# Layer norm and routing of two mixture-of-experts parts merged into one stage on rows

### What does this kernel compute?

```python
x = x + gnn0(layernorm(x), adj)       # tanh(adj * adj), 350 strongest per row, relu(A @ h)
x = x + ffn0(layernorm(x))            # one shared expert and 2 of 8 routed ones, GELU, 128 -> 512 -> 128
x = x + gnn1(layernorm(x), adj)       # 8-head graph attention
x = x + ffn1(layernorm(x))            # 2 of 8 routed experts, SiLU gate, 128 -> 341 -> 128

def layernorm(x):                     # eps 1e-05
    m = mean(x, -1); v = var(x, -1)
    return (x - m) / sqrt(v + eps)

def ffn(x):                           # both parts, in outline
    probs = softmax(x @ Wr)           # 128 -> 8
    w, i = top_k(probs, 2)
    w = w / sum(w)                    # part 1 adds 1e-9 to the sum
    return sum_k w[k] * expert[i[k]](x)
```

### Which lines change?

`layer_norm` is no longer called ahead of the two `dispatch` stages. `dispatch` takes x itself: TensorE turns each tile of x into rows, ScalarE copies them to SBUF, VectorE takes mean and variance of each row (`bn_stats`, `bn_aggr`). The logits are computed from x with a router whose column means have been subtracted, and multiplied by 1/std afterwards. ScalarE writes the normalised rows with scale and bias after the exponential, and copies them to the second set. The shared expert turns its input back from these rows. The front weights are loaded at the end of the graph stage, the back ones after x in `dispatch`. Lines are left out where they are marked.

```diff
@@ filtered_graph, sync
                 run(CHUNKS - 1, 1, False)
+                ex.load_weights(sp)
                 for r in range(RING):
                     sp.wait_ge(edges_out[r], CHUNKS * UNITS // RING * 16)
@@ Experts
         self.whole = s.sbuf("whole", [P, self.count, self.words])
-        self.whole_in = s.sem("whole_in")
-        return [(self.whole[:, e, :], self.raw[e], self.whole_in) for e in range(self.count)]
+
+    def load_weights(self, sp):
+        for e in range(self.count):
+            sp.dma_start(self.whole[:, e, :], self.raw[e]).then_inc(self.whole_in, 16)
@@ dispatch, sync
+                if x_from is not None:
+                    for h in range(2):
+                        sp.dma_start(x[:, h * HALF:(h + 1) * HALF],
+                                     x_from[:, h * HALF:(h + 1) * HALF]).then_inc(x_in[h], 16)
                 for dst, src in ((wr[:, :], w_router), (ident[:, :], a["identity"]), (earlier[:, :], a["earlier"]),
...
+                if x_from is not None:
+                    ex.load_weights(sp)
@@ dispatch, tensor
                 pe.wait_ge(loaded, 6 * 16)
-                for t in range(TILES):
-                    last = nc.tensor.matmul(logit_ps[:, t, :], xn[:, t * P:(t + 1) * P], wr[:, :],
-                                            start=True, stop=True)
+                pe.wait_ge(ones_ready, 2)
+                nc.tensor.matmul(count_ps[:, 0, :], share[:, :], wr[:, :], start=True, stop=True).then_inc(wr_mean, 1)
+                for c in range(CHUNKS):
...
+                    if c >= 4:
+                        pe.wait_ge(copied, c - 3)
+                    for k in range(4):
+                        t = c * 4 + k
+                        last = nc.tensor.transpose(turn_ps[:, c % 4, k * P:(k + 1) * P], x[:, t * P:(t + 1) * P], ident[:, :])
+                    last.then_inc(turned, 1)
+                    pe.wait_ge(wr_ready, 1)
+                    for k in range(4):
+                        t = c * 4 + k
+                        last = nc.tensor.matmul(logit_ps[:, t, :], x[:, t * P:(t + 1) * P], wr_centred[:, :],
+                                                start=True, stop=True)
                 last.then_inc(logits, 1)
-                for c in range(TURNS):
...
@@ dispatch, scalar
+                if x_from is None:
+                    for e in range(STAGED):
+                        take_high(e)
+                        if e >= 2:
+                            take_tile(e - 2)
+                    for c in range(STAGED - 2, CHUNKS):
+                        take_tile(c)
+                    take_std()
+                    late = STAGED
+                else:
+                    for c in range(CHUNKS):
+                        take_tile(c)
+                    for e in range(3):
+                        take_high(e)
+                    take_std()
+                    for e in range(3, STAGED):
+                        take_high(e)
+                    late = STAGED
                 act.wait_ge(shifted, 1)
                 nc.scalar.activation(prob[:, :, :], prob[:, :, :], ACT.Exp).then_inc(powers, 1)
...
+                for c in range(CHUNKS):
+                    if late < ex.count:
+                        take_high(late)
+                        late += 1
+                    for t in range(c * 4, c * 4 + 4):
+                        nc.scalar.activation(rows[0][:, t, 0:P].bitcast(F32), x_tile[:, t, :], ACT.Identity,
+                                             bias=shift[:, t:t + 1], scale=rstd[:, t:t + 1]).then_inc(row0_ready, 1)
+                    act.wait_ge(row0_ready, c * 4 + 4)
+                    four = slice(c * 4, c * 4 + 4)
+                    nc.scalar.copy(rows[1][:, four, 0:P].bitcast(F32), rows[0][:, four, 0:P].bitcast(F32)).then_inc(row1_ready, 1)
@@ dispatch, vector
-                dve.wait_ge(logits, 1)
-                done(nc.vector.tensor_reduce(top[:, :], logit_ps[:, :, :], AX.X, ALU.max))
-                nc.vector.tensor_tensor(prob[:, :, :], logit_ps[:, :, :], wide(top), ALU.subtract).then_inc(shifted, 1)
                 dve.wait_ge(ranked, 1)
                 done(nc.vector.tensor_copy(rank[:, :, :], rank_i[:, :, :]))
+                dve.wait_ge(wr_mean, 1)
+                nc.vector.tensor_tensor(wr_centred[:, :], wr[:, :], count_ps[:, 0, :], ALU.subtract).then_inc(wr_ready, 1)
+                for c in range(CHUNKS + 1):
+                    if c < CHUNKS:
+                        dve.wait_ge(copied, c + 1)
+                        for k in range(4):
+                            last = nc.vector.bn_stats(stats[:, c * 4 + k, :], x_tile[:, c * 4 + k, :])
+                        last.then_inc(stats_ready, 1)
+                    if c:
+                        dve.wait_ge(stats_ready, c)
+                        for t in range(c * 4 - 4, c * 4):
+                            last = nc.vector.bn_aggr(moments[:, t, :], stats[:, t, :])
+                        last.then_inc(moments_ready, 1)
...
+                dve.wait_ge(logits, 1)
+                done(nc.vector.tensor_tensor(hit[:, :, :], logit_ps[:, :, :], wide(rstd), ALU.mult))
+                done(nc.vector.tensor_reduce(top[:, :], hit[:, :, :], AX.X, ALU.max))
+                nc.vector.tensor_tensor(prob[:, :, :], hit[:, :, :], wide(top), ALU.subtract).then_inc(shifted, 1)
@@ experts
+                        source = taken[:, r % ROWS_RING, k, 0:P] if r >= 0 else rows[0][:, q * TILES4 + k, 0:P]
+                        last = nc.tensor.transpose(xt_ps[:, k * P:(k + 1) * P], source.bitcast(F32), ident[:, :])
...
@@ network
-                layer_norm(nc, "norm1", x, xn, a["row_of"], ahead=ex0.stage_weights(st))
-                dispatch(nc, "route0", xn, a["w_router0"], a, None, ex0, rows, slot, expert_of)
+            dispatch(nc, "route0", x, tiles(xn), a["w_router0"], a, None, ex0, rows, slot, expert_of)
...
-            layer_norm(nc, "norm3", x, xn, a["row_of"], x_from=x3, ahead=ex1.stage_weights(st))
-            dispatch(nc, "route1", xn, a["w_router1"], a, 1e-9, ex1, rows, slot, expert_of,
-                     (x, x_tile))
+            ex1.stage_weights(st)
+            dispatch(nc, "route1", x, x_tile, a["w_router1"], a, 1e-9, ex1, rows, slot, expert_of, x3)
```

More of the change, by code:

```diff
@@ L185, in filtered_graph @@
 def filtered_graph(nc, x, xn, x_dram, adj_dram, w_proj, b_proj, w_gcn, b_gcn, absent_dram,
-                   adj_rows, identity_dram, edges_dram):
+                   adj_rows, identity_dram, edges_dram, counts, ex):
     UNIT = 4
@@ L206, in filtered_graph @@
         feat = s.sbuf("feat", [P, 2, W])
-        counts = s.sbuf("counts", [1, N])
         head_ps = s.psum("head_ps", [P, 4, W])
@@ L512, in stage_weights, with dispatch @@
         self.whole = s.sbuf("whole", [P, self.count, self.words])
-        self.whole_in = s.sem("whole_in")
-        return [(self.whole[:, e, :], self.raw[e], self.whole_in) for e in range(self.count)]
-def dispatch(nc, stage, xn, w_router, a, guard, ex, rows, slot, expert_of, x_rows=None):
+    def load_weights(self, sp):
+        for e in range(self.count):
+            sp.dma_start(self.whole[:, e, :], self.raw[e]).then_inc(self.whole_in, 16)
+def dispatch(nc, stage, x, x_tile, w_router, a, guard, ex, rows, slot, expert_of, x_from=None):
     E = 8
+    STATS = 6
+    STEPS_TO_SCAN = 23
     with Scope(nc, stage) as s:
-        wr = s.sbuf("wr", [P, E])
+        wr, wr_centred = s.sbuf("wr", [P, E]), s.sbuf("wr_centred", [P, E])
         ident = s.sbuf("ident", [P, P])
         earlier = s.sbuf("earlier", [P, P])
-        all_ones = s.sbuf("all_ones", [P, P])
+        all_ones, share = s.sbuf("all_ones", [P, P]), s.sbuf("share", [P, P])
         steps512, lower, block_no = (s.sbuf("steps512", [P, E, E]), s.sbuf("lower", [P, E, E]),
@@ L533, in dispatch @@
         parts = s.sbuf("parts", [P, STAGED, 2, ex.words], F32R)
+        stats, moments = s.sbuf("stats", [P, TILES, STATS]), s.sbuf("moments", [P, TILES, 2])
+        rstd, shift = s.sbuf("rstd", [P, TILES]), s.sbuf("shift", [P, TILES])
         rank = s.sbuf("rank", [P, TILES, E])
         rank_i = s.sbuf("rank_i", [P, TILES, E], I32)
-        prob, left, hit, pick1, pick2 = (s.sbuf(n, [P, TILES, E]) for n in ("prob", "left", "hit", "pick1", "pick2"))
+        prob, hit, pick1, pick2 = (s.sbuf(n, [P, TILES, E]) for n in ("prob", "hit", "pick1", "pick2"))
         top, total, best1, best2 = (s.sbuf(n, [P, TILES]) for n in ("top", "total", "best1", "best2"))
@@ L547, in dispatch @@
         count_ps = s.psum("count_ps", [P, 2, E])
-        loaded, ranked, numbered, logits, shifted, powers, step, turned, rows_ready = map(
-            s.sem, ("loaded", "ranked", "numbered", "logits", "shifted", "powers", "step", "turned",
-                    "rows_ready"))
+        x_in = [s.sem(f"x_in{h}") for h in range(2)]
+        loaded, ranked, numbered, logits, shifted, powers, step, turned = map(
```

(107 more changed lines are left out.)

### What does the profiler show before the change?

The page is one execution under the profiler, slowest core; times in us unless marked ns, Lnnn a source line. Parts: engine busy times, 40 slices in busy tenths (PEclk is TensorE's granted clock), DMA queues, the critical chain, the costliest instruction groups (busy, mean ns, idle before and its releaser), DMA issues. The chain is left out here.

```text
span 2263.1 us, 22136 instructions
## 1 busy us (share of the span) xinstructions
PE 1803.7 (80%) x7213; PEld 1010.0 (45%) x7213; DVE 1413.7 (62%) x2061; ACT 1268.8 (56%) x1527; POOL 360.7 (16%) x340
## 2 busy tenths in 40 slices
PE   7899995566994643999999999999999955407993
PEld 2433331555773221555555555555555521305772
DVE  2788883444663266776778677867696752305774
ACT  2344441455671167887878687878787822204451
POOL 0000000573562000000000000000000000572553
PEclk7999996588996666999999999999999986558997
DMA  5699972614664215200310031002201003514665
GB/s 213 222 319 314 315 250 89 261 52 140 212 223 134 78 77 175 78 19 28 103 43 24 1 104 46 29 19 75 70 33 38 1 23 125 230 53 131 215 212 163
DMA packets 136449, 279.26 MB, mean 123 GB/s; under 512 B 17114, under 2 KB 95578, under 8 KB 116762
## 3 DMA queue, kind: packets, MB, share of 16 engines
q1 hardware_dynamic: 126362, 257.36, 34.0%
q0 software_dynamic: 9984, 20.60, 2.7%
HBM read 209.66 MB, written 80.50 MB: 128 GB/s over the span
## 5 line engine op out<-in xcount | busy, mean ns | idle before, releaser
L1541 ACT ACTIVATE rows_picked<-rows_u,rows_big_gap 128x1024 fp8e4<-128x1024 f32 x640 | 691.2, 1139 | 121.5 <-PE rows_sel_ps L1487 103.1
L1487 PE MATMUL rows_sel_ps<-rows_picked,attn_vz 128*102 128x512 fp8e4 x2048 | 530.1, 380 | 28.0 <-DVE rows_sums L1594 22.4
L1650 DVE TENSOR_TENSOR rows_picked<-rows_picked,rows_edges 128x512 int32<-128x512 int32 x512 | 346.0, 685 | 110.3 <-ACT rows_picked L1541 99.2
L1582 DVE TENSOR_SCALAR rows_picked<-rows_u,attn_gap 128x1024 fp8e4<-128x1024 f32 x384 | 286.0, 745 | 130.6 <-PE rows_sel_ps L1487 128.4
L1487 PEld LDWEIGHTS rows_sel_ps<-rows_picked,attn_vz 128*102 128x102 bf16 x2048 | 256.4, 126 | 236.7 <-DVE rows_picked L1650 30.1
L1463 PE MATMUL rows_pair_ps<-rows_edges,attn_vz 128*102 128x512 fp8e4 x1024 | 300.7, 380 | 54.2 <-DMA rows_edges<-edge_bytes 54.2
L302 PE MATMUL graph_feat_ps<-graph_sim,graph_g 128*128 128x512 f32 x512 | 237.0, 606 | 11.1 <-ACT graph_sim L334 11.1
L616 POOL IOTA route_rank_i<- 128x256 int32 x2 | 0.9, 444 | 1512.4 <-issue 1120.0
L954 POOL DMA_INDIRECT sums<-ffn_y_rows,ffn_taken x184 | 193.4, 1051 | 187.4 <-DVE ffn_y_rows L993 144.1
L1463 PEld LDWEIGHTS rows_pair_ps<-rows_edges,attn_vz 128*102 128x102 bf16 x1024 | 130.2, 127 | 176.2 <-issue 101.6
L334 ACT ACTIVATE graph_sim<-graph_sim 128x2048 f32<-128x2048 f32 x64 | 122.3, 1911 | 150.1 <-DVE graph_sim L376 150.1
(11 more groups left out here) (201 smaller groups left out, 2068.8 us busy)
## 6 DMA issues: line engine op xcount, KB each, us to landing
graph_adj<-adj SPq DMA_DIRECT2D x64, 1024.0 KB, 8.0
ffn_wts<-ffn_pack SPq DMA_DIRECT2D x23, 1066.0 KB, 5.5
ffn_wts<-ffn_pack SPq DMA_DIRECT2D x23, 1024.0 KB, 5.0
edge_bytes<-graph_edges SPq DMA_DIRECT2D x64, 256.0 KB, 8.2
rows_edges<-edge_bytes SPq DMA_DIRECT2D x64, 256.0 KB, 3.3
rows_u<-u_rows SPq DMA_DIRECT2D x16, 1024.0 KB, 4.5
ffn_slots<-spare_rows SPq DMA_DIRECT2D x2, 5980.0 KB, 23.2
ffn_taken<-ffn_slots SPq DMA_DIRECT2D x46, 260.0 KB, 5.5
```

The lines of the kernel that those rows point to most:

```text
L1487: last = nc.tensor.matmul(sel_ps[0:2 * PART, i, hf, :], vz[:, j, g, i * 2 * PART:(i + 1) * 2 * PART], mask(picked[:, (n * TILES + j) % RIN ...
L1541: last = nc.scalar.activation(mask(picked[:, (n * TILES + j) % RING, i, :]), u[:, g % 2, i, :], ACT.Relu, bias=big_gap[:, j, h:h + 1], sca ...
L1582: nc.vector.tensor_scalar(mask(picked[:, (n * TILES + j) % RING, i, :]), u[:, g % 2, i, :], gap[:, j, h:h + 1], 2.0, ALU.is_lt, ALU.mult, ...
L1650: nc.vector.tensor_tensor(picked[:, (n * TILES + j) % RING, :, :], picked[:, (n * TILES + j) % RING, :, :], edges[:, j:j + 1, :].broadcast ...
```

### How long did it take before?

| what | value |
|---|---|
| time, median of 3 (lowest, highest) | 2265.66 us (2262.84, 2266.37) |
| profiled execution, its span | 2264.86 us, 2263.1 us |
| busy PE, DVE, ACT, POOL | 1803.7, 1413.7, 1268.8, 360.7 us |
| last store of edge bytes issued | 334.7 us |
| barrier after the edge check, start of the front norm | 353.4 us |
| DMA rate in 353 to 376 us (front weights in flight) | 207 GB/s |
| granted TensorE clock in 376 to 392, 396 to 411, 1922 to 1936 us | 0.50, 0.50, 0.50 |
| first matmul of the back norm | 1879.3 us |
| TensorE idle before the first routed job of the front (521.4 us) | 32.2 us |

### Did it help?

Run time went down by 1.8%.

The changed kernel took 2224.81 us, median of 4 runs (2222.42 to 2229.13), against 2265.7 us before: ratio 0.982, 95% interval 0.9801 to 0.9839. That is 40.9 us less; 2219 us were forecast, in a range of 2205 to 2238. The profiled execution is the slowest of the four, 2229.13 us, with a span of 2227.3 us.

A forecast was written before the change was run, and what follows sets the result against it. The serial path of norm, router, ranks and first scatter of rows was taken to bound both expert parts. Gains of 19 us in front and 28 in back gave 2265.7 - 47 = 2219 us, range 2205 to 2238.

The forecast's parts named there:

- The chances: Whole kernel: faster 0.93, same 0.03, slower 0.04.
- TensorE sets the pace and the statistics hide: Routing stage: TensorE turns and routes 32 tiles in 20 us; 64 statistics instructions at 0.2 to 0.3 us hide under that.
- The one way to slower that was named: Row statistics on VectorE: at 0.9 us per instruction, 58 us per part would end at about 2293 us.
- The front, 19 us: Front expert part: exponential 29 us sooner after stage start, 10 us given back to the weight load, gain 19.
- Why the store is late: Graph stage's end: weights, 4.7 MB, queued ahead of the count store, land at 351 to 358 us, costing 10 us.
- The back, 28 us forecast: Back expert part, input load to first scatter: scatter near 1932 instead of 1960.70, gain 28 us.
- about 23 as before: Back part, behind the scales and weight casts: the rest up to the scatter stays at about 23 us.
- fit beside: Routing stage: ScalarE's row writes, about 17 us, fit beside VectorE's 18 us of ranks.
- The shared expert's added turns: Shared expert: its added turns fall beside the scatter, where TensorE idles 32 us before the first routed job; no cost.
- The early weight load: Graph stage's end: front weights queued at about 335, ahead of the count store of 341.85; 10 us given back.

The follow-up runs named there:

- the four other runs: The changed kernel without GpSimd's subtractions (2221.43 us), count store issued before weights (2225.64), front weights on GpSimd's queue (2225.51), or loaded in the routing stage (2227.31).

### Why was the prediction right, and which terms missed?

**The main cause.** The kernel is 40.9 us faster because the separate norm stage, a serial path ahead of each routing stage (39.1 us in the front, 353.38 to 392.52), is gone from both expert parts, and what does its work now runs beside the routing matmuls. The path stayed the one that ends the kernel: from the back's first scatter to the end it is 302.4 us before and after. In the front the time from the stage's start to the exponential of the softmax fell from 58.2 to 27.5 us; in the back, from the input load to the exponential, from 63.8 to 38.5. With the back part alone changed the kernel took 2242.76 us, 21.8 less than the kernel before beside it, and the first scatter of rows came 19.1 us earlier in the front, while the back's stretch to its own lost 21.5 us, 40.6 together.

**The chances.** The forecast put 0.93 on faster and 0.03 on no change. The kernel is faster, clear of noise, but by 1.8 per cent; read with a margin of 2 per cent (2220.4 us) it counts as unchanged, and the forecast of 2219 us itself lay only 1.4 us beyond that margin. Read so, 0.93 was too high.

**TensorE sets the pace and the statistics hide: right.** The forecast took 20 us for turning and routing 32 tiles at the low clock, with 64 small statistics instructions beside it at a guess of 0.2 to 0.3 us. In the back TensorE went from 1867.83 to 1889.51, 21.7 us, at a granted clock of 0.50 (1.2 GHz). Four `bn_stats` took 0.87 us, four `bn_aggr` 0.36, so 0.31 per tile against 0.6 on TensorE. VectorE waited for ScalarE's tile copy before each group. The one way to slower that was named, 0.9 us for each of these, did not come.

**The front, 19 us: right in the sum, not in its terms.** To the exponential 29 us were forecast and 30.7 came. The store of the edge counts at the graph stage's end was to lose 10 us to the weight load; it lost 6.4 (8.5 us to the next step in place of 2.1). And the stretch from the exponential to the scatter, taken as unchanged at 21.3 us, took 25.2. The sum is 30.7 - 6.4 - 3.9 - 1.35 (the store itself was issued that much later in this execution) = 19.1 us. That it meets the 19 is in part luck: the store's delay was 3.6 us smaller than forecast and the stretch behind the exponential 3.9 longer, and these two misses cancel.

**Why the store is late: right, but with a wrong rate.** The forecast queued the weights ahead of the store, had them land at 351 to 358 us by a rate of 207 to 300 GB/s, and took 10 us of delay. The delay came and was 6.4 us. The 207 GB/s were a mean over 353 to 376 us of the kernel before, a stretch longer than the transfer. In the middle of it the rate was 411 GB/s (last column; the one ahead of it is the DMA engines' share), and from 370 us on nothing moved:

```profile
360.00:365.00 5.00, 5.00 (x11) 0.88 (x10) 1.69 (x3) 1.26 (x2) 0.00 (x0) 1.00 1.02 411
```

In the changed kernel the DMA engines moved over 400 GB/s from 341 to 349 us and nothing more from 351, and the next step began at 351.70. The store needn't share a queue with the weights for this: with the loads issued from GpSimd's queue the next step still began 10.1 us after the store's issue; with the loads moved to the routing stage, 2.1 us. So the weights in flight are the cause, on whichever of the two queues they were. The Trainium skill, "DMA: Bandwidth & Descriptors", section "Issuing engines are not separate DMA queues", says that DMAs from all issuing engines run on the same 16 DMA engines; the 10.1 us agree. Whether the store would wait less as other than a row of one partition wasn't tried.

**The back, 28 us forecast, 21.5 measured: two terms mis-sized.** From TensorE's end to the exponential 4 to 5 us were allowed; it took 7.8 us, 1889.51 to 1897.35. Three weight casts stand ahead of the square root, three more and a table load ahead of the exponential, all on ScalarE. In the front, where no cast stands there, the same step took 2.9 us (385.64 to 388.58); with the front's casts moved there too, by loading the front weights in the routing stage, it took 7.6.

From the exponential to the scatter "about 23 as before" was taken (23.7 in the trace), and it took 27.5. Of the 3.8 us more, 2.8 lie in VectorE's chain, from the exponential's start to its last cast (20.8 us before, 23.6 after), and 1.1 between that cast and the scatter, for which no cause is shown. Before, GpSimd's subtractions of the weights began 11.6 us ahead of the exponential and ended 6.4 us behind it (1925.41 to 1943.41 around 1937.02), and three VectorE instructions in the chain took 1.72 to 2.18 us; with the norm gone the subtractions fall later in the chain and end 11.0 us behind the exponential (1908.36 against 1897.35). VectorE's products of two SBUF tiles then took 2.09 to 2.18 us in place of 0.42, four times. With GpSimd's subtractions left out, VectorE's chain took 16.8 us, and the whole stretch was 23.7 us in the back, 3.8 less. The Trainium skill, "SBUF — State Buffer", section "Who interferes with whom", says that a VectorE instruction with two SBUF inputs contends with a GpSimd one that reads SBUF, and one blocks. The trace agrees: in the same 18.7 us of GpSimd work a product with one input in PSUM took 0.41 us. Two inputs aren't the only case in the trace: the `tensor_scalar` that adds eps to the variances, with one SBUF input, took 2.05 us beside GpSimd's work and 0.18 with the subtractions left out.

**ScalarE's row writes "fit beside" VectorE's ranks: only just.** About 17 us were forecast. From the exponential's end at 389.00 to the last copy's end at 409.43 they took 20.4 us in the front, casts among them, against VectorE's end at 410.11. Without GpSimd's subtractions VectorE was done at 404.31 in the front, and the scatter still came only 24.3 us after the exponential, 0.9 less: ScalarE's last copy ended at 408.61. So two engines bound this stretch, and relieving one of them wins only the gap to the other: 0.7 us lay between the two ends in the front, 3.6 in the back (ScalarE 1917.32, VectorE 1920.96).

**The shared expert's added turns: no cost stands out, as forecast.** From the front's first scatter to the first read of the sums it was 268.9 us before and 267.6 after; over all the profiled executions it was 265.5 and 268.9 without the added turns and 266.8 to 269.8 with them.

**The early weight load.** The forecast gave it only a cost, and named no gain of its own. With the front weights loaded in the routing stage the kernel took 2227.31 us, against 2224.81, within the spread. The routing stage was 9.1 us longer, the graph stage's end 6.4 us shorter.

### What carries over to other kernels?

When a serial stage is folded into the next one, work that used to run beside the old stage moves too: here the weight split fell beside the ranks, and leaving its GpSimd half out gave 3.8 us back in the back part. So price the rest of the chain with its new neighbours, and not "as before". Where two engines end a stretch close behind each other, expect only the gap to the second from relieving the first. A bulk load issued early is not free if a small store that a barrier waits for follows into the same DMA engines.

### What did the runs show that was not expected?

Two things. A store of 16 KB took 6 to 8 us longer to be over when 4.7 MB were in flight, even from another queue. And the stages between the parts, whose instructions are the same, differed by several us between the profiled executions: from the front's first read of the sums to the back's input load it was 1171.4 us before and 1177.4 in the changed kernel. That the change costs something there is not shown: with the back alone changed it was 1174.6 us, and in the four other runs, which have the new front, it was 1171.9 to 1178.3. The view by windows shows one of the stretches in which the changed kernel's profiled execution lost time, and the one behind it, in which it didn't (length, busy time of each engine, granted clock, DMA share, GB/s):

```profile
1457.73:1524.25 66.52, 64.80 (x265) 34.06 (x265) 42.27 (x68) 48.02 (x48) 0.00 (x0) 0.97 0.04 16
1524.25:1578.26 54.01, 52.40 (x240) 28.74 (x239) 40.33 (x64) 46.19 (x47) 0.00 (x0) 1.00 0.32 98
```

The same stretches in the kernel before, at a granted clock of 1.00 throughout:

```profile
1475.34:1540.17 64.83, 63.10 (x265) 33.48 (x265) 42.27 (x68) 47.83 (x48) 0.00 (x0) 1.00 0.04 17
1540.17:1594.18 54.01, 52.41 (x240) 28.73 (x239) 40.33 (x64) 46.19 (x47) 0.00 (x0) 1.00 0.32 98
```

Where the granted clock was at 0.97 for the stretch, it took 1.7 us more; at 1.00 it took the same to the hundredth. Why the clock fell there in some executions is left open. With such differences in a part that was not changed, 3 us between these kernels can't be read from their times, and the stretches were compared instead.
